# First expert layer as one fp32 product in place of three fp32r products of split operands

## What was changed

The four blocks of `fc1` are computed by one fp32 product each. The cut weights, the cut tokens, the instructions that make them and their semaphores are gone. `w1` is loaded into eight buffers, one for each expert, in place of a ring of two, and TensorE waits on the load and on the transposed tokens themselves.

```diff
-        w1_sb = sb("w1_sb", [128, 2, NC1, D])
-        w1_hi = sb("w1_hi", [128, E, NC1, D], F32R)
-        w1_lo = sb("w1_lo", [128, E, NC1, D], F32R)
+        w1_sb = sb("w1_sb", [128, E, NC1, D])
...
-                                if e >= 2:
-                                    sp.wait_ge(w1_ready, e - 1)
-                                sp.dma_start(w1_sb[:, e % 2], w1[:, e]).then_inc(ld_w1[e], 16)
+                                sp.dma_start(w1_sb[:, e], w1[:, e]).then_inc(ld_w1[e], 16)
...
-            def cut_w1(e):
-
-                pool.wait_ge(ld_w1[e], 16)
-                nc.gpsimd.tensor_scalar(w1_hi[:, e], w1_sb[:, e % 2], 1.0, 1.0, ALU.mult, ALU.mult).then_inc(w1_hi_ready, 1)
-                pool.wait_ge(w1_hi_ready, e + 1)
-                nc.gpsimd.tensor_tensor(w1_lo[:, e], w1_sb[:, e % 2], w1_hi[:, e].bitcast(F32), ALU.subtract
-                                        ).then_inc(w1_ready, 1)
...
-                        if idx:
-                            cut_w1(2 * idx - 2)
-                            cut_w1(2 * idx - 1)
                     elif kind == "op":
-                        if idx == 4:
-                            cut_w1(6)
-                            cut_w1(7)
...
                     b, at = idx // 2 - 2, 128 * (idx % 2)
-                    identity(wT_hi[:, b, at:at + 128], m[:, 0:128], c(MOE_B), c(MOE_G))
                     identity(wT[:, b, at:at + 128], m[:, 0:128], c(MOE_B), c(MOE_G)).then_inc(free, 1)
...
-                elif kind == "wT":
-                    wait_read(dve, item)
-                    b, at = idx // 2 - 2, 128 * (idx % 2)
-                    nc.vector.tensor_tensor(wT_lo[:, b, at:at + 128], wT[:, b, at:at + 128],
-                                            wT_hi[:, b, at:at + 128].bitcast(F32), ALU.subtract).then_inc(wT_ready, 1)
...
-                if n == 0:
-                    pe.wait_ge(w1_ready, E)
+                if b == 0:
+                    pe.wait_ge(ld_w1[e], 16)
                 if e == 0:
-                    pe.wait_ge(wT_ready, QT * (b + 1))
+                    for t in range(QT):
+                        wait_read(pe, ("wT", 4 + QT * b + t))
...
                         k, dst = 2 * cp + q, fc1_ring[f % 4][:, L * q:L * (q + 1)]
-                        mm(dst, w1_hi[:, e, k, :], wT_hi[:, b, :], stop=False)
-                        mm(dst, w1_hi[:, e, k, :], wT_lo[:, b, :], start=False, stop=False)
-                        last = mm(dst, w1_lo[:, e, k, :], wT_hi[:, b, :], start=False)
+                        last = mm(dst, w1_sb[:, e, k, :], wT[:, b, :])
                     last.then_inc(fc1_full, 1)
```

More of the change, by code:

```diff
@@ L208, in xattn_moe @@
         yT = wT = xT
-        wT_hi = sb("wT_hi", [128, B, L], F32R)
-        wT_lo = sb("wT_lo", [128, B, L], F32R)
         v_self = sb("v_self", [128, B, 2, H, DH + 1])
@@ L265, in xattn_moe @@
         ld_w2, ld_rw, ld_b2 = sem("ld_w2"), sem("ld_rw"), sem("ld_b2")
-        w1_hi_ready, w1_ready, wT_ready = sem("w1_hi_ready"), sem("w1_ready"), sem("wT_ready")
         ld_id, ld_tri = sem("ld_id"), sem("ld_tri")
```

## What the kernel has to compute

```python
h = _ln(x, ln_g, ln_b)
logits = h @ rw.T + rb
vals, idx = jax.lax.top_k(logits, K)
gates = jax.nn.softmax(vals, axis=-1)
hf = h.reshape(N, D)
h1 = jax.nn.gelu(jnp.einsum('nd,efd->enf', hf, fc1_w) + fc1_b[:, None, :], approximate=False)
eo = jnp.einsum('enf,edf->end', h1, fc2_w) + fc2_b[:, None, :]
```

## Where the time went without the edit

| What | before |
|---|---|
| time, median of 3 | 252.03 us |
| time of the profiled execution (its span) | 252.7 us |
| TensorE matmul busy | 165.1 us, 65% |
| TensorE weight load busy | 128.3 us, 51% |
| VectorE busy | 121.5 us, 48% |
| ScalarE busy | 107.8 us, 43% |
| GpSimd busy | 49.7 us, 20% |
| expert stage | from about 197 us to 250 us |
| granted clock of TensorE, 211.5 to 250 us | 1.00 |

### One profiled run, no edit

One profiled execution on the slowest core, in us unless ns is written; L12 is line 12 of the kernel. 1 busy time (PEld: TensorE's weight loads), 2 busy tenths in 40 slices (PEclk: granted clock), 3 DMA queues, 4 the chain that ended last, 5 costly groups with the idle time before them and its releaser, 6 DMA issues.

```text
span 252.7 us, 4756 instructions
## 1 busy us (share of the span) xinstructions
PE 165.1 (65%) x1862; PEld 128.3 (51%) x1876; DVE 121.5 (48%) x317; ACT 107.8 (43%) x229; POOL 49.7 (20%) x60
## 2 busy tenths in 40 slices
PE   1362371029960199687400795899998998999995
PEld 0131140025740175454200464566777997999994
DVE  5873353016791048999600496489534132521111
ACT  2221010006750066456300375377887835854441
POOL 4915940000125007072100500600000000000000
PEclk9999998558995569999955599599999999999999
DMA  5232322110322160561116107000000000000000
GB/s 129 72 85 83 116 71 99 79 51 4 106 68 90 52 188 30 122 207 56 84 73 171 43 18 188 30 3 1 6 0 3 3 1 3 0 21 4 0 3 21
DMA packets 12850, 15.06 MB, mean 60 GB/s; under 512 B 4643, under 2 KB 9515, under 8 KB 12611
## 3 DMA queue, kind: packets, MB, share of 16 engines
q1 hardware_dynamic: 12826, 14.75, 18.8%
HBM read 11.67 MB, written 3.01 MB: 58 GB/s over the span
## 4 chain that ended last, share of the span: by engine, by line
PE 35%; DMA 34%; DVE 15%; SPq 6%; issue 5%; another core or an unknown queue 2%; ACT 2%; POOL 1%; DVEq 0%; ACTq 0%
PE s L810 21%; DMA q_op<-negmaxT 13%; PE avp L810 9%; DMA scr_q<-part_q 7%; DVE negmax L793 7%; DMA q_op<-scr_q 6%; DMA scr_ks<-part_k 6%; PE misc L810 3%; SPq L354 1%; SPq L382 1%; DVE z_lat L649 1%; DMA x_sb<-x_dram 1%; SPq L375 1%; DMA scr_kc<-part_k 1%
## 5 line engine op out<-in xcount | busy, mean ns | idle before, releaser
L611 ACT ACTIVATE probs<-s 128x512 f32<-128x512 f32 x96 | 54.7, 596 | 71.4 <-PE s L810 70.9
L793 DVE TENSOR_REDUCE negmax<-s 128x1 f32<-128x512 f32 x64 | 40.9, 684 | 25.1 <-PE s L810 19.7
L797 DVE TENSOR_REDUCE negmax<-s 128x2 f32<-128x512 f32 x32 | 20.9, 686 | 42.4 <-PE s L810 42.2
L810 PE MATMUL s<-q_op,k_self 128*128 128x128 bf16 x128 | 17.7, 237 | 30.0 <-DMA q_op<-negmaxT 29.2
L810 PE MATMUL s<-k_cross,q_op 128*128 128x512 bf16 x50 | 20.3, 410 | 23.1 <-DMA q_op<-scr_q 21.8
L589 ACT ACTIVATE probs<-s,col 128x256 f32<-128x256 f32 x64 | 25.0, 473 | 18.8 <-PE s L810 18.8
L810 PEld LDWEIGHTS s<-q_op,k_self 128*128 128x128 bf16 x128 | 13.0, 107 | 34.2 <-DMA q_op<-negmaxT 29.7
L810 PE MATMUL s<-q_op,k_cross 128*128 128x128 bf16 x256 | 25.2, 230 | 1.8 <-issue 0.8
L445 POOL TENSOR_TENSOR rstd<-veps,mhalf 128x1 f32<-128x1 f32 (+2 forms) x12 | 8.0, 662 | 89.4 <-DVE veps L642 89.4
L810 PE MATMUL s<-k_self,q_op 128*128 128x256 bf16 x64 | 17.2, 347 | 11.2 <-DMA q_op<-scr_q 11.0
L810 PEld LDWEIGHTS s<-q_op,k_cross 128*128 128x128 bf16 x256 | 19.1, 103 | 9.3 <-ACT probs L611 3.5
(11 more groups left out here) (102 smaller groups left out, 258.4 us busy)
## 6 DMA issues: line engine op xcount, KB each, us to landing
w_sb<-w_dram SPq DMA_DIRECT2D x16, 256.0 KB, 7.6
k_cross<-scr_kc SPq DMA_DIRECT2D x2, 1152.0 KB
q_op<-scr_q SPq DMA_DIRECT2D x7, 288.0 KB
scr_q<-part_q SPq DMA_DIRECT2D x8, 96.0 KB, 5.1
scr_kc<-part_k SPq DMA_DIRECT2D x2, 384.0 KB, 2.7
k_self<-scr_ks SPq DMA_DIRECT2D x2, 288.0 KB
k_self<-scr_ks SPq DMA_DIRECT2D x1, 576.0 KB
aw<-attn_w_dram SPq DMA_DIRECT2D x2, 256.0 KB, 3.9
```

The lines of the kernel that those rows point to most:

```text
L611: nc.scalar.activation(probs[:, n % NP_TILES, :], score_banks[pass2_bank(n)], ACT.Exp, scale=SCALE).then_inc(probs_ready, 1)
L793: nc.vector.tensor_reduce(negmax[:, u % 2, h:h + 1], s1[:, n % S1_BANKS, :], AXX, ALU.max, negate=True).then_inc(s1_read, 1)
L797: nc.vector.tensor_reduce(negmax[:, u % 2, h - 1:h + 1], s1[:, n % S1_BANKS, :].rearrange("p (h k) -> p h k", h=2), AXX, ALU.max, negate=T ...
L810: return nc.tensor.matmul(dst, lhsT, rhs, start=start, stop=stop)
```

## Forecast, written ahead of the run

The prediction took TensorE to bound the kernel where the change acts. From 252.0 us it added 3.4 us for fc1 and took off 0.2 us for the token cut, giving 255.2 us, range 253.6 to 257.0 us.

## Timing with the edit

Run time went up by 2.4%.

The changed kernel took 257.12 us (median of 4 executions, 254.63 to 257.76) against 252.53 us before (4 executions). The ratio is 1.024 with a 95% interval of 1.017 to 1.031. A second set of four executions of the same kernel gave 255.18 us and a ratio of 1.012 (1.005 to 1.020). All 8 executions of the changed kernel have a mean of 255.9 us, all 24 of the kernel before one of 252.7 us, so the change costs about 3.3 us, with an uncertainty of about 1 us (an estimate from the scatter); executions of either kernel scatter by some 4 us.

The account below looks back on a forecast made before the run.

Parts of the forecast that it names:

- TensorE is the limit: Expert stage: matmuls busy all 6.39 us of two steps at clock 1.00, so fc1's price goes straight to the end, sixteen times.
- The price of the product, +3.4 us: fc1 in expert steps: 1.70 us as fp32 against 1.49 us as fp32r, 0.21 us more per expert, 3.4 us for sixteen.
- The 1.3 us that the prediction set aside: Start of fc1: if the pause after the first product stays with fp32, 0.08 us more per step, 1.3 us on top.
- The cuts are off the chain but for 0.2 us: Removed cuts, copy and changed loads release nothing waited for last, except one VectorE instruction of 0.20 us, the tokens' low part.
- The rival with 251.8 us: If GpSimd's w1 cuts cause two holes in the chain, they go, 3.4 us is given back, time 251.8 us; called unlikely.
- the holes of 1.37 and 2.08 us in the chain: Two chain holes with no releaser named while GpSimd cuts w1; thought to be TensorE running slowly after a wait.

## Afterwards

### Why the prediction was wrong

**The cause.** One fp32 product of 256 columns takes TensorE 432 ns (two half products of 216 ns), three fp32r products of the same shape 351 ns (117 ns each). Four blocks cost 1.73 us in place of 1.40 us, and an expert step 3.51 us in place of 3.19 us. From the first `fc1` product to the end the changed kernel takes 63.5 us in both its profiles, the kernel before 58.7 us: 4.8 us more. Fifteen steps of 0.32 us make this; the first one is only 0.09 us longer (2.45 us to the second `fc1`, in place of 2.36 us), since TensorE waited 0.18 us for the gates there before. With the fp32 product alone put into the old kernel, and every cut kept, the step is the same 3.51 us and the stage the same 63.5 us; with the old product and seven of the eight weight cuts left out it is 58.8 us. Attention gives about 1.5 us of the 4.8 us back (3.3 us net over 8 and 24 executions, uncertain by about 1 us).

**TensorE is the limit: right.** The prediction said that what `fc1` costs TensorE goes straight to the end. TensorE is busy for 7.02 of 7.02 us of two steps after the change, at clock 1.00. With one of the three fp32r products taken out, the step fell from 3.19 to 2.74 us, four times 117 ns within 0.02 us.

**The price of the product, +3.4 us: this step failed.** The mechanism was right and the term too small; it measured 4.8 us. The prediction read 1.49 us for the old `fc1` and 1.70 us for `fc2` off two starts. But the first fp32r product behind fp32 ones is recorded early, 0.03 us behind the last half product, and its successor 0.20 us later. That took 0.08 us away from `fc2` and gave it to `fc1`, which counted twice: the old price came out at 1.49 in place of 1.40 us, and the half product at 106 in place of 112 ns, so the new price at 1.70 in place of 1.73 us. The sum of both, 3.19 us, was right. The 1.3 us that the prediction set aside, should the pause stay, were no pause at all: the step of 2.74 us with two fp32r products is eight times 117 ns and 1.79 us for `fc2`, and leaves no room for one. The distance of the inner products (117 ns) and the end of the step would have given 12 x 117 = 1.40 us and 3.19 - 1.40 = 1.79 us for 16 half products of 112 ns. Taking 1.79 us for the new `fc1` too, which moves as many columns in half as many instructions, the estimate would have been 0.39 us more for each step; it measured 1.73 us and 0.33 us.

By the Trainium skill, page "FP8 and Floating Point Precision", section "TensorE Precision Notes", true fp32 is four passes through the array. An estimate by four passes of 117 ns would be 468 ns for one product; the trace has 432 ns, 8% less, and the measurement decides.

**The cuts are off the chain but for 0.2 us: right for the tokens, wrong for the weights.** From the first product behind the last query fetch to the first `fc1` product, both profiles of the changed kernel take 34.0 to 34.1 us. Three others, with the tokens still cut and the clock at 1.00 from 162.4 us on, as in the changed kernel, take 34.2 to 34.3 us. That is the 0.2 us of the prediction.

The weight cuts were not free. A VectorE cast of 128x128 takes 0.91 us while GpSimd subtracts (1.27 us) and 0.23 us without, and the chain of waits of the kernel before runs through it. From the start of GpSimd's power (`rstd`) for the normalisation of this block to the issue of the store of the query part, the three profiled kernels in which GpSimd makes two cuts there take 5.32 to 5.33 us, and the four profiles without the second of them 4.64 to 4.69 us. This 0.68 us is what was shown. The other operation that ran beside a cut, a normalisation (0.63 us before, 0.34 us in the changed kernel), gave nothing back: from the first product behind the fetch ahead of it to the store behind it the kernel before takes 8.1 us and the changed one 8.7 us. With the old product and seven of eight weight cuts gone, the mean time was 1.1 us lower (251.5 against 252.6 us), with an uncertainty of about 1.4 us. The loads, which no longer wait for cuts, are no rival: in all profiles they are issued 0.8 us behind the same fetches of the queries. With the cuts moved behind attention the cast was back at 0.23 us, and ranking operations of about 0.22 us rose to 1.26 and 1.32 us beside the moved cuts.

By the Trainium skill, page "SBUF — State Buffer", section "Who interferes with whom", VectorE and GpSimd share a pair of ports, which a cast, a tensor_scalar or an operation with two SBUF inputs can contend for and a tensor_reduce never does. The trace agrees: the reductions for the row maxima kept 0.69 us beside the cuts.

**The rival with 251.8 us: it did not come.** It said that the holes of 1.37 and 2.08 us in the chain are made by the cuts; the prediction held them to be TensorE running slowly after a wait. The stretch around the smaller one did not shrink (8.1 and 8.7 us, as above). The larger one is TensorE at half clock: 32 small products take 1.90 us there with granted clock 0.50 in the kernel before, and 1.20 us in the changed kernel, where the clock returned to 1.00 earlier. The window of that stretch before, and behind it after; the third number from the right is the granted clock:

```profile
161.30:164.50 3.20, 2.87 (x40) 1.88 (x40) 1.10 (x3) 0.93 (x3) 2.14 (x3) 0.50 0.01 3
```

```profile
161.30:164.50 3.20, 3.17 (x68) 2.05 (x60) 2.16 (x5) 2.12 (x5) 0.00 (x0) 1.00 0.01 3
```

The late clock costs 1.3 us: from the first product behind the last query fetch to the first `fc1` product the kernel before takes 35.6 us, and the old kernel with the fp32 product alone 35.5 us. The third profile with the cuts in attention, that with two fp32r products, takes 34.3 us, as long as those with the tokens cut and no weight cut there. So the cuts do not cost this by themselves. Whether they make a late clock likelier stays open: between 162.4 and 164.5 us the clock was 0.50 in two profiles with the cuts in attention, but 1.00 in the third and in all four without them, and the two are profiles of long executions of their kernels.

**The time.** The forecast was 255.2 us with 253.6 to 257.0 us; measured were 257.12 us, 0.1 us above that range, and 255.18 us in the second set. Slower was right. The forecast also started from 252.0 us, where the mean of all executions before is 252.7 us. That the forecast change of 3.2 us is so near to the 3.3 us of all executions is luck: 1.4 us too little for the product and about 1.3 us too little for what attention gives back nearly cancel.

### What to carry to other kernels

Price a matmul by the distance of equal neighbours in the middle of a run, and check that the parts add up to the period; the first instruction after a change of type or shape is recorded at another offset. Three fp32r products of cut operands are cheaper on TensorE than one fp32 product (351 against 432 ns for 256 columns), so with this shape the trade pays as long as the cutting costs less than 81 ns for each block on the engine that limits. Compare stages between marks on the engine that limits: a mark on ScalarE moved here by 0.34 us against TensorE, because an instruction ahead of it was gone. An idle GpSimd is not free to use: its long operations on SBUF should stand where VectorE only reduces from PSUM, not beside its casts and SBUF operations.

### What the runs showed of the hardware that was not expected

- A half product of 128 columns stands 112 ns behind the one before, one of 256 columns 216 ns, and an fp32r product of 256 columns 117 ns.
- The first fp32r product behind fp32 ones is recorded 0.03 us after the last of them, and the next one 0.20 us later; the step is still the sum of its products (3.19 us, and 2.74 us with four fewer).
- A VectorE operation that GpSimd holds up ends within 0.1 us of the end of GpSimd's instruction: the cast that starts at 99.64 us and takes 0.91 us ends at 100.55 us, the subtraction at 100.47 us. An operation of 0.22 us can so take 1.3 us.
- Behind the wait on the last query fetch TensorE's granted clock stood at 0.50, the 1.2 GHz level, 1 us behind the first product in every profile, and returned to 1.00 later. At 0.50 the 32 small products took 1.90 us, and 1.06 us at clock 1.00 later in the same attention stage.
